# Nystrom attention on one core: scores taken from the tokens through folded f16 weights, column groups for the output, part of the softmax on GpSimd

### Which function is being tuned?

```python
t = to_tokens(x)                       # (32, 1024, 64), read by the layer as 2 sequences of 16,384
xn = (t - mu) * rsqrt(var + eps) * ln_w + ln_b
q, k, v = split(xn @ w_qkv)            # 8 heads of 16
q = q * 16 ** -0.5
q_l, k_l = means of q and k over windows          # 32 landmarks a row
a1 = softmax(q @ k_l.T); a2 = softmax(q_l @ k_l.T); a3 = softmax(q_l @ k.T)
out = a1 @ pinv(a2) @ (a3 @ v)
out = out + depthwise_conv(v, res_w)   # 33 taps along the tokens, one filter a head
t = t + (x + out @ w_out + b_out)
```

### What does the change do?

q and k are no longer made. The landmark rows `kb` and `qb` (one block of columns a head) are multiplied by the transposed projection weights `wt` instead, a use called `g` of 2x256 f32 columns; the result is split into f16 `ghi` (ScalarE) and `glo` (VectorE), and both kinds of score are then taken straight from the f16 tokens `xs` in two f16 matmuls each. The norm's scale and shift go into the tokens, so that biases and masks of the value weights vanish. The value `v` is evicted by ScalarE instead of VectorE. The residual convolution uses blocks that are shifted by half a block (33 instead of 32 of them), so two banded products do instead of three. `av` and `n2` are taken for 64 columns instead of 128; `out` is written as two groups of 64 columns, one a half `g`, at PSUM partitions 0 and 64. The multiply of the softmax of `sim1` and the landmark rows go from VectorE to GpSimd. The order is new too: `mt`, `a1t`, `n2` of an item, and `out` of a pair, run inside the next item, and the front of the next item (`g`, `v`, `vt`) runs inside this one, ahead of `e3t` of the second head group. The first pair and the last are written out outside the loop, and a tail finishes the last item. In `landmarks` one more VectorE instruction prepares `xm`; in `token_norm` one product takes the scale with it.

```diff
+                dve.tensor_scalar(a.xm[:, :, :], a.xm[:, :, :], 1.0 / LT, a.lnb[:, :], ALU.mult, ALU.add).then_inc(s.xm, 1)
...
-USES = [("sim3", "a"), ("sim3", "a"), ("sim1", "v"), ("sim1", "v"), ("sim1", "v"), ("sim1", "v"), ("res", "v"), ("res", "v"),
-        ("e3t", "a"), ("e3t", "a"), ("sim3", "a"), ("sim3", "a"), ("av", "v"), ("e3t", "a"), ("e3t", "a"), ("av", "v"),
-        ("q", "a"), ("q", "a"), ("mt", "v"), ("k", "a"), ("k", "a"), ("n2", "v"), ("v", "v"), ("v", "v"),
-        ("a1t", "a"), ("a1t", "a"), ("a1t", "a"), ("a1t", "a"), ("vt", "a"), ("vt", "a"), ("out", "v"), ("out", "v")]
+USES = [("sim3", "a"), ("sim3", "a"), ("sim1", "v"), ("sim1", "v"), ("sim1", "v"), ("sim1", "v"), ("mt", "v"),
+        ("a1t", "a"), ("a1t", "a"), ("a1t", "a"), ("a1t", "a"), ("n2", "v"), ("-", "-"), ("-", "-"), ("res", "v"), ("res", "v"),
+        ("out", "v"), ("out", "v"), ("e3t", "a"), ("e3t", "a"), ("sim3", "a"), ("sim3", "a"), ("av", "v"), ("g", "v"),
+        ("v", "a"), ("v", "a"), ("vt", "a"), ("vt", "a"), ("e3t", "a"), ("e3t", "a"), ("av", "v"), ("-", "-")]
...
-PER = {e: sum(x == e for _, x in USES) for e in "av"}
...
+SEQUENCE = {"p": list(range(NU)), "a": [k for k, (_, e) in enumerate(USES) if e == "a"],
+            "v": [use("sim1", 0), use("sim1", 1), use("mt"), use("sim1", 2), use("sim1", 3), use("n2"), use("out", 0), use("out", 1),
+                  use("res", 0), use("res", 1), use("av", 0), use("g"), use("av", 1)]}
+PER = {e: len(SEQUENCE[e]) for e in "av"}
...
-            xs=([P, L], F16), q=([P, L], F32), k=([P, L], F32), v=([P, L], F32), vc=([P, 2, L], F32), vt=([P, TT, P], F32),
-            vb=([P, Q, L // Q], F32), qb=([P, H, LM], F32), kb=([P, H, LM], F32), e1=([P, 4, 2 * H, LM], F32),
-            a1t=([P, 2, 2, L], F32), e3=([P, 2, L], F32), e3t=([P, 2, TT, P], F32), avb=([P, 2, P], F32),
-            mtb=([P, H, LM], F32), n2=([P, 2, 2, P], F32), mx=([P, 4, 2 * H], F32), sm=([P, 4, 2 * H], F32),
...
+            xs=([P, 2, L], F16), v=([P, L + Q], F32), vc=([P, 2, L], F32), vt=([P, 2, TT, P], F32), vb=([P, Q, L // Q + 1], F32),
+            qb=([P, H, LM], F32), kb=([P, H, LM], F32), ghi=([P, 2, H * LM], F16), glo=([P, 2, H * LM], F16),
+            e1=([P, 2, 4, 2 * H, LM], F32), a1t=([P, 2, 2, L], F32), e3=([P, 2, L], F32), e3t=([P, 2, TT, P], F32),
+            avb=([P, 2, P], F32), mtb=([P, H, LM], F32), n2=([P, 2, 2, C], F32), mx=([P, 4, 2 * H], F32), sm=([P, 4, 2 * H], F32),
+            m3=([P, 2], F32), b3=([P, 2], F32), s3=([P, 2], F32), r3=([P, 2], F32), tin=([P, L], F32)))
...
+                def sim3(p, h, hh, kind):
...
                     for e in range(2):
...
+                        k = use("sim3", 2 * hh + e)
+                        o = begin(p, k)
+                        for part in (t.ghi, t.glo):
+                            mm = pe.matmul(o, part[:, 1, P * hh:P * hh + P], t.xs[:, h, BK * e:BK * e + BK],
+                                           start=(part is t.ghi), stop=(part is t.glo))
+                        mm.then_inc(s.ps, count(kind, k, "p"))
...
+                    for u in range(4):
+                        k = use("sim1", u)
+                        o = begin(p, k)
+                        for j in range(2):
+                            x = t.xs[:, h, P * (2 * u + j):P * (2 * u + j) + P]
+                            pe.matmul(o[:, 256 * j:256 * j + 256], x, t.ghi[:, 0, :], start=True, stop=False)
+                            mm = pe.matmul(o[:, 256 * j:256 * j + 256], x, t.glo[:, 0, :], start=False, stop=True)
+                        mm.then_inc(s.ps, count(kind, k, "p"))
...
-                            pe.matmul(o[:, P * j:P * j + P], x, a.wqkv_hi[:, 2, :], start=True, stop=False)
-                            mm = pe.matmul(o[:, P * j:P * j + P], x, a.wqkv_lo[:, 2, :], start=False, stop=True)
-                        mm.then_inc(s.ps, 1 + skip * e)
...
+                        src = t.vb[:, DH * e:DH * e + DH, :]
+                        k = use("res", e)
+                        o = begin(p, k).rearrange("p (i k) -> p i k", i=DH)
+                        pe.matmul(o, a.taps[:, e, 0, :], src[:, :, 1:], start=True, stop=False)
+                        pe.matmul(o, a.taps[:, e, 1, :], src[:, :, :-1], start=False, stop=True).then_inc(s.ps, count(kind, k, "p"))
...
+                    for j in range(TT):
+                        mm = pe.matmul(o[:, 0:C], t.e3t[:, hh, j, :], t.vt[:, h, j, C * hh:C * hh + C], start=(j == 0), stop=(j == TT - 1))
+                    mm.then_inc(s.ps, count(kind, k, "p"))
...
+                        for hh in range(2):
+                            for g in range(2):
+                                pe.matmul(o[C * g:C * g + C, :], t.n2[:, g, hh, :], t.a1t[:, g, hh, tok], start=(hh == 0), stop=False)
                         for g in range(2):
-                            for hh in range(2):
-                                pe.matmul(o, t.n2[:, g, hh, :], t.a1t[:, g, hh, tok], start=(g == 0 and hh == 0), stop=False)
-                            mm = pe.matmul(o, a.wout[:, g, :], t.vc[:, g, tok], start=False, stop=(g == 1))
-                        mm.then_inc(s.ps, 3 if last and e == 0 else 1)
...
+                            mm = pe.matmul(o[C * g:C * g + C, :], a.wout[:, :], t.vc[:, g, tok], start=False, stop=True)
+                        mm.then_inc(s.ps, count(kind, k, "p"))
...
+                    k = use("g")
+                    o = begin(p, k)
+                    for j, src in enumerate((t.kb, t.qb)):
+                        pe.wait_ge(s.kq, 2 * p + j + 1)
+                        mm = pe.matmul(o[:, 256 * j:256 * j + 256], a.wt[:, j, :], src[:, :, :].rearrange("p h m -> p (h m)"), start=True, stop=True)
+                    mm.then_inc(s.ps, count(kind, k, "p"))
+                    pe.wait_ge(s.xs, p + 1)
+                    for e in range(2):
+                        k = use("v", e)
+                        o = begin(p, k)
...
+                        pe.matmul(o, a.wv_hi[:, :], x, start=True, stop=False)
+                        pe.matmul(o, a.wv_lo[:, :], x, start=False, stop=True).then_inc(s.ps, count(kind, k, "p"))
...
+                        for j in range(4):
+                            x = t.xs[:, h, P * (4 * e + j):P * (4 * e + j) + P]
+                            pe.matmul(o[:, P * j:P * j + P], x, a.wv_hi[:, :], start=True, stop=False)
+                            mm = pe.matmul(o[:, P * j:P * j + P], x, a.wv_lo[:, :], start=False, stop=True)
+                        mm.then_inc(s.ps, count(kind, k, "p"))
...
+                def batch(bb, h, kind):
+                    p = bb * 2 + h + 1
+                    emptied(pe, p - 1, use("g"))
+                    sim3(p, h, 0, kind)
+                    sim1(p, h, kind)
+                    if kind != "first":
+                        back(p, bb, h, kind)
+                    pe.wait_ge(s.vbl, p)
+                    residual(p, kind)
+                    if kind == "even":
+                        output(p, kind)
+                    transpose3(p, 0, kind)
+                    sim3(p, h, 1, kind)
+                    weighted(p, h, 0, kind)
+                    if kind != "last":
+                        front(p, 1 - h, kind)
+                    transpose3(p, 1, kind)
+                    weighted(p, h, 1, kind)
...
+                def front(p, h, kind):
+                    filled(act, p, use("g"))
+                    act.activation(t.ghi[:, :, :].rearrange("p k n -> p (k n)"), bank[use("g") % NBANK], ACT.Copy, scale=WSC).then_inc(s.ghi, 1)
+                    for e in range(2):
...
+                        act.activation(t.vt[:, h, 4 * e:4 * e + 4, :].rearrange("p j n -> p (j n)"), bank[k % NBANK], ACT.Copy,
+                                       scale=1.0 / SC).then_inc(s.aa, count(kind, k, "a"))
...
+                def batch(bb, h, kind):
...
+                    exp3(p, 0, kind)
...
+                        rows1(p, 1 - h, 1, kind)
+                        rows1(p, 1 - h, 2, kind)
+                    exp1(p, h, 2)
+                    if prev:
+                        rows1(p, 1 - h, 3, kind)
+                    exp1(p, h, 3)
+                    columns3(p, 0, kind)
+                    exp3(p, 1, kind)
+                    if kind != "last":
+                        front(p, 1 - h, kind)
+                    columns3(p, 1, kind)
+                    if kind != "last" and (not isinstance(bb, int) or bb < HB - 1):
+                        high(bb + 1, h)
...
+                def batch(bb, h, kind):
+                    p = bb * 2 + h + 1
+                    if kind != "last":
+                        landmark_rows(p, bb + HB if h == 0 else bb + 1)
                     for u in range(4):
...
+                        pool.wait_ge(s.rc, 4 * (p - 1) + u + 1)
+                        e1 = t.e1[:, h, u, :, :]
+                        pool.tensor_tensor(e1, e1, t.sm[:, u, :].unsqueeze(2).to_broadcast([P, 2 * H, LM]), ALU.mult).then_inc(s.a1, 1)
...
```

(111 more changed lines are left out.)

436 lines of the change are left out of this document (181 added, 255 removed).

### What does the profiler show before the change?

The page is one execution under the profiler, slowest core; times in us unless marked ns, Lnnn a source line. Parts: engine busy times, 40 slices in busy tenths (PEclk is TensorE's granted clock), DMA queues, the critical chain, the costliest instruction groups (busy, mean ns, idle before and its releaser), DMA issues. The chain is left out here.

```text
span 4707.6 us, 106629 instructions
## 1 busy us (share of the span) xinstructions
PE 3722.3 (79%) x42878; PEld 2085.7 (44%) x42878; DVE 2576.8 (55%) x3921; ACT 1750.3 (37%) x3394; POOL 350.3 (7%) x281
## 2 busy tenths in 40 slices
PE   1389999999999999999946556999999997555554
PEld 0144444444444444444413445666666663222222
DVE  6356666566566665666447434777777774322111
ACT  0234444444444444444333001444444443333332
POOL 0001111111111111111111000000000000000000
PEclk9699999999999999999967566999999999655555
DMA  6545453435354534444141000000000000000000
GB/s 120 108 102 123 98 123 94 119 97 125 93 124 97 124 95 118 101 121 105 33 101 49 4 5 8 9 9 9 4 9 9 9 9 1 1 18 0 18 18 18
DMA packets 95269, 285.61 MB, mean 61 GB/s; under 512 B 34747, under 2 KB 43075, under 8 KB 74403
## 3 DMA queue, kind: packets, MB, share of 16 engines
q1 hardware_dynamic: 91491, 269.10, 24.2%
q0 software_dynamic: 3392, 10.89, 1.0%
HBM read 49.09 MB, written 25.37 MB: 16 GB/s over the span
## 5 line engine op out<-in xcount | busy, mean ns | idle before, releaser
L475 PE MATMUL ps<-conv_hi,cw_glu_hi 128*128 128x512 f16 x2048 | 784.7, 383 | 22.2 <-issue 21.0
L477 PE MATMUL ps<-conv_hi,cw_glu_lo 128*128 128x512 f16 x2048 | 782.6, 382 | 8.6 <-issue 8.6
L476 PE MATMUL ps<-conv_lo,cw_glu_hi 128*128 128x512 f16 x2048 | 782.7, 382 | 0.0
L1768 PE MATMUL ps<-rn_yx,fw_vw 128*32 128x32 f32 x4096 | 331.4, 252 | 315.7 <-ACT rn_yx L1779 313.5
L468 PE MATMUL ps<-conv_zz,cw_toep 64*32 64x64 f32 x16384 | 299.7, 222 | 137.3 <-DMA conv_zz<-conv_zw 105.7
L1768 PEld LDWEIGHTS ps<-rn_yx,fw_vw 128*32 128x32 f32 x4096 | 193.5, 141 | 453.7 <-ACT rn_yx L1779 451.3
L706 DVE STREAM_TRANSPOSE conv_y<-conv_zw 128x512 f32<-128x512 f32 x256 | 159.4, 680 | 427.1 <-ACT conv_zw L566 426.7
L468 PEld LDWEIGHTS ps<-conv_zz,cw_toep 64*32 64x32 f32 x16384 | 257.1, 109 | 270.3 <-issue 270.1
L1779 ACT ACTIVATE rn_yx<-ps 64x32 f32<-64x32 f32 x1024 | 194.6, 190 | 427.3 <-PE ps L1768 427.1
L566 ACT ACTIVATE conv_zw<-ps 128x512 f32<-128x512 f32 x256 | 151.3, 597 | 522.5 <-PE ps L468 522.4
L476 PEld LDWEIGHTS ps<-conv_lo,cw_glu_hi 128*128 128x128 f16 x2048 | 201.7, 98 | 286.0 <-issue 91.6
(11 more groups left out here) (330 smaller groups left out, 5829.5 us busy)
## 6 DMA issues: line engine op xcount, KB each, us to landing
conv_zz<-conv_zw SPq DMA_DIRECT2D x256, 264.0 KB, 5.0
conv_zz<-conv_zw SPq DMA_DIRECT2D x256, 263.9 KB, 5.3
conv_z<-conv_zs SPq DMA_DIRECT2D x64, 1024.0 KB, 6.6
conv_xio<-in_x_dram SPq DMA_DIRECT2D x64, 256.0 KB, 5.1
prep_xall<-in_x_dram SPq DMA_DIRECT2D x8, 1024.0 KB, 28.7
conv_tokens<-conv_xio POOLq DMA_DIRECT2D x32, 256.0 KB, 2.9
aw_x<-conv_tokens SPq DMA_DIRECT2D x8, 1024.0 KB, 22.8
attn_residual<-tn_res SPq DMA_DIRECT2D x32, 256.0 KB, 3.0
```

What stands on the lines that cost most here:

```text
L475: pe.matmul(o, w.glu_hi[:, k, col], cell(t.hi, par, k, j), start=(k == 0), stop=False)
L476: pe.matmul(o, w.glu_hi[:, k, col], cell(t.lo, par, k, j), start=False, stop=False)
L477: return pe.matmul(o, w.glu_lo[:, k, col], cell(t.hi, par, k, j), start=False, stop=(k == CH - 1))
L1768: mm = pe.matmul(ps[k:k + Q, n % 8, 0:B], f.vw[:, k:k + Q], t.yx[:, n, :], start=True, stop=True)
```

### How fast was the old version?

| what | value |
|---|---|
| median of 3 runs | 4709.82 us (4703.17 to 4715.74) |
| the profiled execution's own time | 4709.31 us |
| its span | 4707.6 us |
| TensorE busy, whole span | 3722.3 us (79%) |
| VectorE, ScalarE, GpSimd busy | 2576.8, 1750.3, 350.3 us |
| `attention`, first `high` to last `out` | 1013 us |

### What was predicted before the run?

TensorE bounded `attention` (58.5 of 62.8 us a pair); after the change, waits decide. Start 5, items 41, 373.5, 294, 17.4 and tail 10 make 741 against 1013: 4709.3 - 272 = 4437, taken as 4438; 8-in-10 range 4395 to 4522.

### What happened to the run time?

The edit saved 4.5% of the run time.

The changed kernel took 4499.65 us (median of four runs, 4486.09 to 4502.65), the kernel before on the same chip 4712.02: a ratio of 0.9546, 95% interval 0.9522 to 0.9571. I had forecast 4438, with 4395 to 4522 for 8 in 10. The time lies in that range and outside the likeliest case's own, 4415 to 4470, by 30 us.

A forecast was written before the change was run, and what follows sets the result against it.

The forecast's parts named there:

- the walk: `attention` along its waits: items 21.0 us without output, 24.9 with, 45.9 a pair, 741 in all; chance 0.56 (4438).
- the case of the clock: Clock falls in TensorE's 2.6 us idle stretch, items without output: 16 to 54 us more, 4454 to 4492; chance 0.14.
- column groups that don't overlap: In `out`, the two column groups run one after another: 10.3 us, 82 more in all, 4520; chance 0.11.
- TensorE's terms: TensorE's work in `attention`, priced by pace: 17.2 us an item plus 5.15 for `out`, 39.6 a pair.
- VectorE's and ScalarE's work: Work in `attention`: VectorE 19.0 us an item, 38 a pair; ScalarE gets to 28 a pair.
- The port: VectorE's `low` and GpSimd's work share an SBUF port pair, which goes to whichever starts first, for the whole instruction.
- `low` goes first: In items without output, `low` starts before GpSimd, which the sum just ahead of it wakes; `low` starts at 11.7.
- this sign of being wrong: On VectorE: wrong if `low` is stretched beside GpSimd with something waiting on it.
- The worst case of 15 us: GpSimd wins the port against `low` each time: 0.95 us an item without output, 15 us in all.
- do so only in part (6.5): In `out`, column groups gain only 1.6 times: 6.5 us an output, 4459; part of the column-groups rival, chance 0.11.
- GpSimd slows all of VectorE: In `attention`, no VectorE instruction runs beside GpSimd: 9.6 us a pair, 154 more, 4590; chance 0.06.
- The half clock for the whole stage: `attention` at 1.2 GHz throughout: TensorE's 39.6 us become 79.2 a pair, 262 more than before, 4972; chance 0.01.

The follow-up runs named there:

- eight products: Changed kernel plus eight more f16 products ahead of the second `av` in items without the output, results unchanged: 4476.04 us, ratio 0.9493.
- the run with wider `av`: Changed kernel with the products of `av` at 128 columns again instead of 64: 4482.63 us, ratio 0.9497.
- the added ones: Changed kernel with each bank of `res` getting its first product twice, so twelve passes an item: 4544.42 us, ratio 0.963.
- the nine edited kernels: The follow-up runs, all edits of the changed kernel (4499.65 us): from 4431.03 to 4544.42 us.
- the run that removed it: Changed kernel with ScalarE evicting the second head group's transposed scores right behind `ghi`, ahead of `v` and `vt`: 4458.2 us, ratio 0.9465.

### Why was the prediction right, and where it missed?

Of the 50 us by which the stage missed the walk, 0.5 lie in its start, 6.7 in the first two items, 39 in the 29 in the middle (706.2 us against 667.5), 3 in the last item, 0.6 in the tail. The middle splits so: a pair without a fall is 46.83 us for 45.9, 14 us in all; `low` held by GpSimd in five of these items, 4.5 us; the rest, about 20, is the clock, whose falls add up to 21 us in the timeline and whose removal with eight products took 17 us off the stage and 24 off the median.

The range holds the time in part by luck. No case of the prediction gives 4500 us: the walk ends at 4470 and the case of the clock at 4492, and the range went on to 4522 only for column groups that don't overlap, which did not happen. What gave the time is the clock, a walk that was too short and a held `low` together, and the prediction priced these one by one.

- **The clock** was the step that failed: I took a clock "near 1.00" as likeliest and its fall as a rival with 0.14. Its range, 4454 to 4492, rests on a price of 1 to 3.4 us an item that the prediction does not work out (the earlier trace rows show only what a slow pass costs); the falls measured 0.8 to 2.5 us, so the price was about right. I weighed my 2.6 us of idle against the 3.17 of `conv` on one side and `ffn_norm` on the other. The stretch turned out 2.25, and it was enough in 13 of 15 pairs: the mean clock of the stage was 0.94. The Trainium skill, TensorE: Matmul & The Clock Gate, in its part on the clock gate, ties the clock to how busy TensorE has been just before. The run with eight products agrees: with the idle stretch filled, the clock was 0.99 for 0.95. In the run with wider `av` the clock was 0.97 for 0.95 with the idle stretch unchanged, and no row gives the reason.
- **The walk** had the right chain. 21.0 us was 21.26 (3420.58 to 3441.84) and 24.9 was 25.56 (46.82 less 21.26): a few tenths too short in both. The idle stretch (2.25 us for 2.6), ScalarE's five evictions and the wait of VectorE for `out` are where they were put.
- **TensorE's terms** held: `out` 5.30 for 5.15, `res` 1.72 for four passes, exactly as the added ones cost, `av` with 64 columns no cheaper. The prediction did not ask what narrower products would do to the clock.
- **VectorE's and ScalarE's work** held: 18.5 and 12.5 us an item for 19.0 and 14. ScalarE's was priced a little high.
- **The port.** "`low` goes first" held in most items; in six GpSimd went first, 0.89 us each and 5.4 us in all. They are six of the 16 items without the output, where the two start 0.05 us apart; in those with it the product starts 0.15 us behind `low` and never won. The second maximum waits behind `low` there, so this sign of being wrong, which the prediction had named, did appear. The worst case of 15 us did not come. The Trainium skill, SBUF — State Buffer, on the two sides of SBUF, gives the port to whichever of two such instructions starts first. In the rows above `low` starts 0.05 us ahead both times, and once it loses, so the starts in a trace don't tell the winner.
- **The rivals.** That the column groups don't overlap (10.3 us) or do so only in part (6.5) is out by the 5.30 us of `out`. That GpSimd slows all of VectorE, 9.6 us a pair, is out by the pair of 46.83 us, 0.93 more than walked. The half clock for the whole stage is out by its 0.94.
- **The rest of the miss**, some 14 us, is the median against the profiled execution. The granted clock over the whole program was 0.857 in the profiled one and 0.851 to 0.855 in the others. A part can lie ahead of `attention`: the profiles of the nine edited kernels, whose code is the same up to there, begin it between 2901.6 and 2917.3 us, and this one at 2901.7. What follows `attention` takes 793 us in all ten. How the 14 us are shared between the earlier stages and more falls in `attention`, no trace of the slower executions shows; that stays open.

### What carries over to other kernels?

When a change shortens the bounding engine's work until a chain of waits sets the time, price the idle stretch that it leaves on TensorE twice: once as time, once as the clock. Here the clock cost about 20 us (24 between the medians), while the idle time itself was worth only 6 in the run that removed it, since most of the stall came back at the next item's `a1t`. Then look at the order of evictions on the engine behind it. What the next matmul needs comes ahead of what is needed an item later. An eviction whose late result would delay the next item's first step comes first of all, if it fits into the time in which TensorE still works on its transposes.
